# The second layer's two attentions of a six-block decoder: the maximum's split through PSUM, scores and exponentials by single heads in three banks, side work in four

## The chip, the cores and the metric

One core of one Trainium2 chip runs the whole program in one launch. The metric is the device time of that launch in microseconds (us); less is better. A core has five engines with queues of their own: TensorE (PE in the rows, and PEld for its weight loads), VectorE (DVE), ScalarE (ACT), GpSimd (POOL) and SyncE (SP), which issues most DMA transfers. They wait for one another by semaphores alone.

## The reference, cut to what matters

A decoder of two layers over x of 4 x 512 x 256 float32. Each layer is attention, cross attention over a context of 4 x 1601 x 128, and a feed-forward block, each on a layer norm of x and added to x. The change touches the second layer's first two blocks:

```python
# self attention: 16 heads of 16, q and k root-mean-square normed by head
scores = jnp.einsum('bhsd,bhtd->bhst', q, k) * scale
attn = jax.nn.softmax(scores, axis=-1)
out = jnp.einsum('bhst,bhtd->bhsd', attn, v)
...
# cross attention: a causal one over x itself, and one over the context
att = jnp.einsum('bhqd,bhkd->bhqk', q, k) * scale
att = jnp.where(causal[None, None], att, -jnp.inf)
y = jnp.einsum('bhqk,bhkd->bhqd', jax.nn.softmax(att, axis=-1), v)
attc = jnp.einsum('bhqd,bhkd->bhqk', qc, kc) * scale
y = y + jnp.einsum('bhqk,bhkd->bhqd', jax.nn.softmax(attc, axis=-1), vc)
```

## The kernel before

Six blocks run one after another. The self attention (tiles named `sa_`) and the cross attention (`xa_`) share the classes `Plan` and `Attention`. Work is cut into calls: one batch, one kind (self; own, the causal one; con, the one over the context) and a group of four heads. There are 16 calls of each kind. In the cross attention own and con alternate.

q and k are split into three bfloat16 parts by GpSimd, stored to DRAM, and loaded back stacked, so that 96 rows of a matmul give a float32-like product. A call has two passes over its scores.

The first pass finds the maximum of each query over the keys. A unit ("max", call, j) is one matmul (L1713, for the causal kind a second one with the mask, L1716) into one side bank of PSUM, and one reduce_max by VectorE (L1784) out of it. A call has 16 of them (self, own) or 64 (con, in four chunks of 400 or 401 keys). Then `dve_m3` reduces the chunks, negates, and splits the maximum into three bfloat16 parts in `m3`, in a chain of five small instructions of 128 x 16 elements (L1806, L1809, L1811, L1813, L1815), each of which waits for the one before by a semaphore. Four "turn" units transpose the parts (L1688), and ScalarE copies them as three more rows under q (L1848).

The second pass computes scores with keys on the partitions (`pe_scores`, L1731, 99 rows, the maximum already in), takes the exponential of them (`act_exp`, L1868), and multiplies by the values (`pe_values`, L1750), accumulating in bank 7. A pair is two heads of one tile of 128 keys; a call has 8 pairs (self, own) or 26 (con). Before, a pair has two banks of four, its two scores signal together, one exponential takes both heads (1024 elements), and the matmuls of pair p wait until the exponential of pair p-2 is done.

The side banks are 4, 5 and 6. Every unit that needs one (max, turn, out, the projections of the next batch, the output projection) takes the next of them in the order of `Plan`, `index[unit] % SIDES`, and waits until the unit that had it before was freed. `Plan` writes the order out: `beside` has the side units for each half of a pair, spread evenly over the places of a call. During a call the maxima of the calls after it are computed, so all engines go through one fixed order. While the second pass of batch b runs, `prep` makes q, k and v of batch b+1: matmuls on TensorE, copies out of PSUM on ScalarE and VectorE, the splits on GpSimd (L2308, L2310, L2313, L2315 in the cross attention).

Of the kernel before, what the change touches and what calls it, by code (L numbers as in the profile page):

```python
# [1611 lines left out]
class Attention:  # L1612
# [10 lines left out]

    PAIRS, SIDES, PROBS = 2, 3, 4
    SCALE = HD ** -0.5
    LINKS = 4

    def __init__(self, k, sb, sem, bank, plan, prep, project, y, also):
        self.k, self.bank, self.plan, self.prep, self.project, self.y, self.also = k, bank, plan, prep, project, y, also
        self.calls = plan.calls  # L1630
        self.part = [sb(f"at_part{i}", [P, TT, 4, 4]) for i in range(2)]
        self.mx, self.rest = sb("at_mx", [P, TT * 4]), sb("at_rest", [P, TT * 4])
        self.m3 = sb("at_m3", [P, TT * 4, 3], BF16)
        self.pr = sb("at_pr", [P, self.PROBS, 2, T])
        self.yT = sb("at_yT", [P, T])
        self.rec = sb("at_rec", [P, TT, 4])
        self.side_free = [sem(f"at_side_free{i}") for i in range(self.SIDES)]
        (self.side_full, self.s_m3, self.s_link, self.scored, self.weighed, self.summed, self.s_yT, self.s_rec,
         self.s_y, self.s_clean) = (sem(f"at_{x}") for x in (
             "side_full", "m3", "link", "scored", "weighed", "summed", "yT", "rec", "y", "clean"))  # L1640

    def side_bank(self, j):
        return self.bank[:, 4 + j % self.SIDES, :]

# [30 lines left out]
    def pe_unit(self, pe, unit):  # L1675
# [9 lines left out]
        elif what == "turn":  # L1685
            pe.wait_ge(self.s_m3, i + 1)
            for t in range(TT):
# [32 lines left out]
    def pe_scores(self, pe, c, s):  # L1720
        kt, pp = divmod(s, 2)
        at, kn = c.kind.tiles[kt]
        lo, hi = self.span(c, kt)
        pair = c.pair0 + s
        if kt == 0:
            self.freed(pe, ("turn", c.n, 2 * pp))
            self.freed(pe, ("turn", c.n, 2 * pp + 1))
        if pair >= self.PAIRS:
            pe.wait_ge(self.weighed, pair - self.PAIRS + 1)
        for a in range(2):  # L1730
            mm = pe.matmul(self.bank[0:kn, 2 * (pair % self.PAIRS) + a, 0:hi - lo],  # L1731
                           c.kind.k[c.u][0:Heads.FULL, 2 * pp + a, at:at + kn],
                           c.kind.q[c.u][0:Heads.FULL, 2 * pp + a, lo:hi], start=True, stop=True)
        if c.kind.causal:
            for a in range(2):
                mm = pe.matmul(self.bank[:, 2 * (pair % self.PAIRS) + a, 0:P], self.k.identb[:],
                               self.k.mask_kq[:], start=False, stop=True, skip_group_check=True)
        mm.then_inc(self.scored, 1)

    def pe_values(self, pe, c, kt):  # L1740
# [6 lines left out]
        pair = c.pair0 + 2 * kt  # L1747
        pe.wait_ge(self.weighed, pair + 2)
        for h in range(4):
# [28 lines left out]
    def dve_unit(self, dve, unit):  # L1778
        what, i, step = unit
        if what == "max":  # L1780
            c = self.calls[i]
            t, h, chunk, _, N = self.maximum_of(c, step)
            self.filled(dve, unit)
            self.free(dve.reduce_max(self.part[i % 2][:, t, h, chunk:chunk + 1],  # L1784
                                     self.side_bank(self.plan.index[unit])[:, 0:N], axis=AX), unit)
        elif what == "m3":
# [13 lines left out]

    def dve_m3(self, dve, c):
        n = c.n * self.LINKS
        self.freed(dve, ("max", c.n, c.kind.NM - 1))
        if c.n:
            self.filled(dve, ("turn", c.n - 1, 3))
        dve.reduce_max(self.mx[:], self.part[c.n % 2][:, :, :, 0:len(c.kind.chunks)].rearrange("p t h c -> p (t h) c"),  # L1806
                       axis=AX, negate=True).then_inc(self.s_link, 1)
        dve.wait_ge(self.s_link, n + 1)
        dve.tensor_copy(self.m3[:, :, 0], self.mx[:]).then_inc(self.s_link, 1)  # L1809
        dve.wait_ge(self.s_link, n + 2)  # L1810
        dve.tensor_tensor(self.rest[:], self.mx[:], self.m3[:, :, 0], ALU.subtract).then_inc(self.s_link, 1)  # L1811
        dve.wait_ge(self.s_link, n + 3)
        dve.tensor_copy(self.m3[:, :, 1], self.rest[:]).then_inc(self.s_link, 1)  # L1813
        dve.wait_ge(self.s_link, n + 4)
        dve.tensor_tensor(self.m3[:, :, 2], self.rest[:], self.m3[:, :, 1], ALU.subtract).then_inc(self.s_m3, 1)  # L1815

# [42 lines left out]
    def act_exp(self, act, c, s):  # L1859
# [3 lines left out]
        pair = c.pair0 + s  # L1863
        act.wait_ge(self.scored, pair + 1)
        if pair >= self.PROBS:
            act.wait_ge(self.summed, (pair - self.PROBS) // 2 + 1)
        r = 2 * (pair % self.PAIRS)
        act.activation(self.pr[0:kn, pair % self.PROBS, :, 0:hi - lo], self.bank[0:kn, r:r + 2, 0:hi - lo],  # L1868
                       ACT.Exp, scale=self.SCALE).then_inc(self.weighed, 1)

# [28 lines left out]
    def sp_load(self, sp, kind, b, g):  # L1899
# [3 lines left out]
        if before:  # L1903
            sp.wait_ge(self.scored, self.scored_until(before[-1]))
        kind.load(sp, b, g)
# [759 lines left out]
```

## Time and profile before

| what | value |
|---|---|
| time, median of 3 runs | 3258.19 us (3254.14 to 3261.97) |
| the profiled execution's own time | 3259.82 us |
| its span, first to last instruction | 3258.1 us |
| mean granted TensorE clock | 0.900 |
| PE, DVE, ACT, POOL busy | 82%, 59%, 38%, 15% of the span |
| self attention, loop over its calls | from about 1606 to 1925 us |
| cross attention, loop over its calls | from about 2005 to 3080 us |

Times in views are microseconds from the span's start. A row of a group gives the busy time, the mean duration in ns, and the engine's idle time just before the instructions, with who ended it. Matmuls overlap, and their ends are modelled; the time from one start to the next tells what one costs. The granted clock is 1.00 at TensorE's upper level of 2.4 GHz and 0.50 at its lower level of 1.2 GHz.

### The profile page before, as it was taken

Reading aid. Unit: us, or ns where it says so; the run is one execution under the profiler, and the core shown is the slowest. Engines: PE = TensorE matmul, PEld = TensorE weight load, DVE = VectorE, ACT = ScalarE, POOL = GpSimd, SP = SyncE. Lnnn points to the kernel's source line nnn. Section 1 sums busy time; section 2 is a strip of 40 time slices with the busy share of each in tenths; the row PEclk is TensorE's granted clock in tenths of the full one; section 3 lists DMA queues with packets and bytes.
Section 4 is the critical chain, followed back from the end, with each engine's and each line's share of the span. In section 5 each row is a group of like instructions: output and inputs, shape, how many; then the busy total and the mean of one; then the engine's idle time right before and its main releaser. Section 6 shows DMA issues by size and latency. Waiting matters only on the chain. (4 is left out here: it accounts for less than half of the span.)

```text
span 3258.1 us, 39551 instructions
## 1 busy us (share of the span) xinstructions
PE 2677.0 (82%) x14766; PEld 1504.8 (46%) x14766; DVE 1927.9 (59%) x3633; ACT 1234.0 (38%) x1847; POOL 502.3 (15%) x272
## 2 busy tenths in 40 slices
PE   4888888888689579994578976988988988999868
PEld 3555555555457468883223333333333333333336
DVE  5676766767434501114567744767766766777485
ACT  1232232322123012221255651555655654666630
POOL 3000000000000322222542126022023012100000
PEclk8899999899789689997689986899999999999989
DMA  1000000000100556651221205222221312211000
GB/s 41 13 18 15 12 18 9 18 15 12 49 21 21 188 156 191 192 168 55 68 74 53 78 35 138 61 70 71 48 70 30 100 34 66 79 33 28 1 28 26
DMA packets 130846, 195.84 MB, mean 60 GB/s; under 512 B 15740, under 2 KB 109576, under 8 KB 124808
## 3 DMA queue, kind: packets, MB, share of 16 engines
q1 hardware_dynamic: 122536, 183.57, 19.7%
q0 software_dynamic: 8160, 10.26, 1.8%
q8 instruction: 95, 1.56, 0.2%
q14 instruction: 55, 0.45, 0.0%
HBM read 138.26 MB, written 55.53 MB: 59 GB/s over the span
## 5 line engine op out<-in xcount | busy, mean ns | idle before, releaser
L1784 DVE TENSOR_REDUCE xa_at_part<-xa_bank 128x1 f32<-128x400 f32 (+5 forms) x1280 | 644.4, 552 | 267.1 <-PE xa_bank L1713 154.0
L1868 ACT ACTIVATE xa_at_pr<-xa_bank 128x1024 f32<-128x1024 f32 (+4 forms) x544 | 505.3, 947 | 308.3 <-PE xa_bank L1731 219.0
L1713 PE MATMUL xa_bank<-xa_con_k,xa_con_q 96*128 96x400 bf16 (+1 forms) x1024 | 312.3, 350 | 43.7 <-DVE xa_at_part L1784 34.9
L1713 PEld LDWEIGHTS xa_bank<-xa_con_k,xa_con_q 96*128 96x128 bf16 x1024 | 96.4, 98 | 352.9 <-DVE xa_at_part L1784 194.4
L1731 PE MATMUL xa_bank<-xa_con_q,xa_con_k 99*128 99x512 bf16 (+1 forms) x832 | 252.5, 386 | 1.8 <-ACT xa_con_q L1848 0.6
L1750 PE MATMUL xa_bank<-xa_at_pr,xa_con_V 128*17 128x512 f32 (+1 forms) x1664 | 224.1, 611 | 0.4 <-ACT xa_at_pr L1868 0.4
L1443 ACT ACTIVATE ex_hT<-ex_bank,ex_b 128x256 f32<-128x256 f32 x184 | 87.1, 473 | 294.3 <-PE ex_bank L1293 294.3
L1784 DVE TENSOR_REDUCE sa_at_part<-sa_bank 128x1 f32<-128x512 f32 x256 | 161.6, 683 | 61.3 <-PE sa_bank L1713 61.3
L1293 PE MATMUL ex_bank<-ex_xsT,ex_W 128*128 128x256 f32 x736 | 164.2, 382 | 0.9 <-DVE ex_xsT L1387 0.9
L1305 PE MATMUL ex_bank<-ex_W,ex_hT 128*128 128x256 f32 x736 | 162.7, 380 | 0.0
L1868 ACT ACTIVATE sa_at_pr<-sa_bank 128x1024 f32<-128x1024 f32 x128 | 129.0, 1022 | 64.0 <-PE sa_bank L1731 62.7
L1293 PEld LDWEIGHTS ex_bank<-ex_xsT,ex_W 128*128 128x128 f32 x736 | 141.2, 192 | 20.3 <-issue 1.2
L1305 PEld LDWEIGHTS ex_bank<-ex_W,ex_hT 128*128 128x128 f32 x736 | 138.4, 190 | 17.6
L2308 POOL TENSOR_TENSOR xa_parts<-xa_full,c_one 128x1536 bf16<-128x1536 f32 (+1 forms) x16 | 44.8, 2801 | 624.9 <-ACT xa_full L2289 614.7
L756 ACT ACTIVATE ga_sq<-ga_o 128x1024 f32<-128x1024 f32 x16 | 16.9, 1056 | 325.4 <-DVE ga_o L644 325.4
L549 DVE SCALAR_TENSOR_TENSOR ga_cv<-ga_bank,ga_taps,ga_cv 128x511 f32<-128x511 f32 (+2 forms) x192 | 134.0, 738 | 1.8
L1713 PE MATMUL sa_bank<-sa_sa_k,sa_sa_q 96*128 96x512 bf16 x256 | 94.8, 416 | 41.4 <-DMA sa_sa_k<-sa_k_parts 19.6
L1387 DVE COPY ex_xsT<-ex_bank 128x512 f32<-128x512 f32 x23 | 15.9, 692 | 178.5 <-PE ex_bank L1279 178.5
L385 PE MATMUL ga_bank<-ga_xT,ga_w 128*128 (+3 forms) x256 | 120.8, 614 | 0.8 <-DVE ga_small L561 0.8
L628 DVE TENSOR_TENSOR ga_Wm<-ga_bank,ga_Dm 128x1024 f32<-128x1024 f32 x96 | 113.3, 1217 | 3.4 <-PE ga_bank L440 3.3
L370 POOL COPY ga_Gn<-ga_G 96x128 bf16 x16 | 5.9, 368 | 694.0 <-PE ga_bank L416 693.6
L1242 POOL DMA_INDIRECT ex_sums<-ex_y,ex_xs x46 | 71.5, 1555 | 266.4 <-DVE ex_y L1397 266.4
(418 smaller groups left out, 4802.9 us busy)
## 6 DMA issues: line engine op xcount, KB each, us to landing
ex_W<-in_ex_w SPq DMA_DIRECT2D x46, 1024.0 KB, 7.1
con_k_parts<-xa_parts SPq DMA_DIRECT2D x24, 400.2 KB
xa_con_k<-con_k_parts SPq DMA_DIRECT2D x16, 600.4 KB, 7.9
ga_w<-in_ga_w SPq DMA_DIRECT2D x16, 448.0 KB
xa_con_k<-con_k_parts SPq DMA_DIRECT2D x16, 400.2 KB, 9.6
sa_q_parts<-sa_parts SPq DMA_DIRECT2D x48, 128.0 KB
sa_sa_q<-sa_q_parts SPq DMA_DIRECT2D x16, 384.0 KB, 3.8
own_q_parts<-xa_parts SPq DMA_DIRECT2D x48, 128.0 KB
```

Of the source, the lines that this page charges most:

```text
L385: mm = pe.matmul(bank[0:M, m, :], w[:, h, m * P:m * P + M], xT[:, h, bass.ds(b * T, T)], start=h == 0, stop=h == KD - 1)
L549: ins = dve.scalar_tensor_tensor(cv[0:M, m, lag:], bank[0:M, m, 0:T - lag], taps[0:M, m, KW - 1 - lag:KW - lag], cv[0:M, m, lag:], ALU.mul ...
L628: dve.tensor_tensor(Wm[:, cc], pair(cc), Dm[:, cc], ALU.mult).then_inc(s_Wm, 1)
L1242: pool.indirect_dma_start(sum_d, bass.IndirectOffsetOnAxis(ap=xs[j % 4][:, a, D:D + 1].bitcast(U32), axis=0), y[j % 2][:, a, :], None, com ...
L1293: mm = pe.matmul(bank[:, f % 4, 0:SLOT], W1[i][:, h, f * P:(f + 1) * P], xsT[u][:, h, :], start=h == 0, stop=h == KD - 1)
L1305: mm = pe.matmul(bank[:, 4 + a, 0:D], hT[u][:, f, a * P:(a + 1) * P], W2[i][:, f, :], start=f == 0, stop=f == FT - 1)
L1443: act.activation(hT[j % 2][:, f, :], bank[:, f % 4, 0:SLOT], ACT.Relu, bias=b1[j % 3][:, f:f + 1]).then_inc(s_hr, 1)
L1713: mm = pe.matmul(dst[:, 0:N], c.kind.q[c.u][0:Heads.ROWS, h, t * P:(t + 1) * P], c.kind.k[c.u][0:Heads.ROWS, h, at:at + N], start=True, st ...
L1731: mm = pe.matmul(self.bank[0:kn, 2 * (pair % self.PAIRS) + a, 0:hi - lo], c.kind.k[c.u][0:Heads.FULL, 2 * pp + a, at:at + kn], c.kind.q[c. ...
L1750: mm = pe.matmul(self.bank[h * SH:h * SH + HD + 1, 7, lo:hi], c.kind.V[c.b % 2][0:kn, kt, 4 * c.g + h, :], self.pr[0:kn, (pair + h // 2) % ...
L1784: self.free(dve.reduce_max(self.part[i % 2][:, t, h, chunk:chunk + 1], self.side_bank(self.plan.index[unit])[:, 0:N], axis=AX), unit)
L1868: act.activation(self.pr[0:kn, pair % self.PROBS, :, 0:hi - lo], self.bank[0:kn, r:r + 2, 0:hi - lo], ACT.Exp, scale=self.SCALE).then_inc( ...
```

## The change

Three things are changed, in both attentions.

The maximum's chain. `mx` and `rest`, the float32 tiles between its five steps, are no longer tiles of SBUF: they are columns 480 to 511 of the side bank that held the call's last max unit. That bank is freed by the chain's last step, not by its last reduce_max, and the turn units wait for that.

The scores. `PAIRS = 2` (two pairs, four banks) becomes `SCORES = 3`: banks 0, 1 and 2 hold one head each. Each head's matmul (with the causal kind's mask matmul right behind it) signals by itself, the exponential is one instruction per head (512 elements where it was 1024), and head number n waits until the exponential of head n-3 is done.

The side banks. `SIDES` goes from 3 to 4: banks 3, 4, 5 and 6.

```diff
-    PAIRS, SIDES, PROBS = 2, 3, 4
+    SCORES, SIDES, PROBS = 3, 4, 4
...
-        self.mx, self.rest = sb("at_mx", [P, TT * 4]), sb("at_rest", [P, TT * 4])
...
-        return self.bank[:, 4 + j % self.SIDES, :]
+        return self.bank[:, self.SCORES + j % self.SIDES, :]
...
-            pe.wait_ge(self.s_m3, i + 1)
+            self.freed(pe, ("max", i, self.calls[i].kind.NM - 1))
...
-        if pair >= self.PAIRS:
-            pe.wait_ge(self.weighed, pair - self.PAIRS + 1)
         for a in range(2):
-            mm = pe.matmul(self.bank[0:kn, 2 * (pair % self.PAIRS) + a, 0:hi - lo],
-                           c.kind.k[c.u][0:Heads.FULL, 2 * pp + a, at:at + kn],
+            one = 2 * pair + a
+            if one >= self.SCORES:
+                pe.wait_ge(self.weighed, one - self.SCORES + 1)
+            dst = self.bank[:, one % self.SCORES, :]
+            mm = pe.matmul(dst[0:kn, 0:hi - lo], c.kind.k[c.u][0:Heads.FULL, 2 * pp + a, at:at + kn],
                            c.kind.q[c.u][0:Heads.FULL, 2 * pp + a, lo:hi], start=True, stop=True)
-        if c.kind.causal:
-            for a in range(2):
-                mm = pe.matmul(self.bank[:, 2 * (pair % self.PAIRS) + a, 0:P], self.k.identb[:],
-                               self.k.mask_kq[:], start=False, stop=True, skip_group_check=True)
-        mm.then_inc(self.scored, 1)
+            if c.kind.causal:
+                mm = pe.matmul(dst[:, 0:P], self.k.identb[:], self.k.mask_kq[:], start=False, stop=True,
+                               skip_group_check=True)
+            mm.then_inc(self.scored, 1)
...
-        pe.wait_ge(self.weighed, pair + 2)
+        pe.wait_ge(self.weighed, 2 * pair + 4)
...
+            top = dve.reduce_max(self.part[i % 2][:, t, h, chunk:chunk + 1],
+                                 self.side_bank(self.plan.index[unit])[:, 0:N], axis=AX)
+            if step < c.kind.NM - 1:
+                self.free(top, unit)
+            else:
+                top.then_inc(self.s_link, 1)
...
     def dve_m3(self, dve, c):
+
         n = c.n * self.LINKS
-        self.freed(dve, ("max", c.n, c.kind.NM - 1))
+        last = "max", c.n, c.kind.NM - 1
+        mx, rest = (self.side_bank(self.plan.index[last])[:, 480 + 16 * i:496 + 16 * i] for i in range(2))
+        dve.wait_ge(self.s_link, n + 1)
...
-        dve.tensor_copy(self.m3[:, :, 0], self.mx[:]).then_inc(self.s_link, 1)
-        dve.wait_ge(self.s_link, n + 2)
-        dve.tensor_tensor(self.rest[:], self.mx[:], self.m3[:, :, 0], ALU.subtract).then_inc(self.s_link, 1)
+        dve.tensor_copy(self.m3[:, :, 0], mx).then_inc(self.s_link, 1)
         dve.wait_ge(self.s_link, n + 3)
-        dve.tensor_copy(self.m3[:, :, 1], self.rest[:]).then_inc(self.s_link, 1)
+        dve.tensor_tensor(rest, mx, self.m3[:, :, 0], ALU.subtract).then_inc(self.s_link, 1)
         dve.wait_ge(self.s_link, n + 4)
-        dve.tensor_tensor(self.m3[:, :, 2], self.rest[:], self.m3[:, :, 1], ALU.subtract).then_inc(self.s_m3, 1)
+        dve.tensor_copy(self.m3[:, :, 1], rest).then_inc(self.s_link, 1)
+        dve.wait_ge(self.s_link, n + 5)
+        self.free(dve.tensor_tensor(self.m3[:, :, 2], rest, self.m3[:, :, 1], ALU.subtract), last)
...
-        act.wait_ge(self.scored, pair + 1)
         if pair >= self.PROBS:
             act.wait_ge(self.summed, (pair - self.PROBS) // 2 + 1)
-        r = 2 * (pair % self.PAIRS)
-        act.activation(self.pr[0:kn, pair % self.PROBS, :, 0:hi - lo], self.bank[0:kn, r:r + 2, 0:hi - lo],
-                       ACT.Exp, scale=self.SCALE).then_inc(self.weighed, 1)
+        for a in range(2):
+            one = 2 * pair + a
+            act.wait_ge(self.scored, one + 1)
+            act.activation(self.pr[0:kn, pair % self.PROBS, a, 0:hi - lo], self.bank[0:kn, one % self.SCORES, 0:hi - lo],
+                           ACT.Exp, scale=self.SCALE).then_inc(self.weighed, 1)
```

On VectorE, in the last calls of the cross attention, the chain between two maxima stands like this before (`xa_at_part` has the maxima by chunk, `xa_at_m` the bfloat16 parts):

```order
L1784 TENSOR_REDUCE xa_at_part<-xa_bank 128x1 x5
L1806 TENSOR_REDUCE xa_at_mx<-xa_at_part 128x16
L1809 CAST xa_at_m<-xa_at_mx 128x16
L1811 TENSOR_TENSOR xa_at_rest<-xa_at_mx,xa_at_m 128x16
L1813 CAST xa_at_m<-xa_at_rest 128x16
L1815 TENSOR_TENSOR xa_at_m<-xa_at_rest,xa_at_m 128x16
```

And at the same place after:

```order
L1783 TENSOR_REDUCE xa_at_part<-xa_bank 128x1 x5
L1812 TENSOR_REDUCE xa_bank<-xa_at_part 128x16
L1815 CAST xa_at_m<-xa_bank 128x16
L1817 TENSOR_TENSOR xa_bank<-xa_bank,xa_at_m 128x16
L1819 CAST xa_at_m<-xa_bank 128x16
L1821 TENSOR_TENSOR xa_at_m<-xa_bank,xa_at_m 128x16
```

The five instructions stay in place and in size; what moved is where the float32 values lie, so that each of the last four reads one operand from PSUM, and none reads two from SBUF.

On ScalarE, from the last own call into the last con call (`xa_at_pr` has the exponentials, `xa_con_q` the copied maxima), before:

```order
L1868 ACTIVATE xa_at_pr<-xa_bank 128x2x256 x2
L1868 ACTIVATE xa_at_pr<-xa_bank 128x2x128
L1848 ACTIVATE xa_con_q<-xa_bank 3x512 x2
L1868 ACTIVATE xa_at_pr<-xa_bank 128x2x128
L1848 ACTIVATE xa_con_q<-xa_bank 3x512 x2
L1868 ACTIVATE xa_at_pr<-xa_bank 128x1024 x2
L1875 ACTIVATE xa_at_yT<-xa_bank 128x512
```

And after:

```order
L1875 ACTIVATE xa_at_pr<-xa_bank 128x256 x4
L1875 ACTIVATE xa_at_pr<-xa_bank 128x128 x2
L1854 ACTIVATE xa_con_q<-xa_bank 3x512 x2
L1875 ACTIVATE xa_at_pr<-xa_bank 128x128 x2
L1854 ACTIVATE xa_con_q<-xa_bank 3x512 x2
L1875 ACTIVATE xa_at_pr<-xa_bank 128x512 x4
L1882 ACTIVATE xa_at_yT<-xa_bank 128x512
```

Each exponential over two heads became two over one head, and the copies of the turns stay between the same pairs. On TensorE the order of scores, side units and values is the same in both, but for the causal kind, where the mask's matmul now stands behind each head's score and not behind both.

## Rows read from the trace of the kernel before

**Rows 1.** The page: the span, and busy time by engine.

```profile
span 3258.1 us, 39551 instructions
PE 2677.0 (82%) x14766; PEld 1504.8 (46%) x14766; DVE 1927.9 (59%) x3633; ACT 1234.0 (38%) x1847; POOL 502.3 (15%) x272
```

**Rows 2.** Windows: stretch, length, busy time (instructions) by engine, granted clock, DMA.

```profile
1606.42:1831.28 224.86, 189.38 (x989) 76.59 (x992) 158.75 (x274) 118.55 (x155) 78.90 (x33) 0.89 0.24 64
2556.72:2836.62 279.90, 250.45 (x1542) 100.84 (x1540) 198.32 (x401) 157.85 (x197) 49.40 (x17) 0.94 0.25 61
2836.62:2899.04 62.42, 58.40 (x384) 24.32 (x382) 45.22 (x97) 37.69 (x47) 0.00 (x0) 0.95 0.27 63
2952.33:3005.61 53.28, 51.12 (x359) 19.05 (x358) 42.88 (x94) 36.60 (x45) 0.00 (x0) 1.00 0.00 1
2757.40:2761.20 3.80, 1.03 (x8) 0.51 (x6) 3.66 (x5) 1.08 (x2) 3.72 (x2) 1.00 0.02 4
2761.20:2768.00 6.80, 5.93 (x35) 3.11 (x36) 1.56 (x6) 2.25 (x5) 3.30 (x2) 0.50 0.00 1
```

**Rows 3.** Windows of L1809, L1811, L1813, L1815 alone, a row each: VectorE's busy time.

```profile
1600.00:3060.00 1460.00, 22.20 (x48) 0.92 0.25 61
1600.00:3060.00 1460.00, 19.44 (x48) 0.92 0.25 61
1600.00:3060.00 1460.00, 44.33 (x48) 0.92 0.25 61
1600.00:3060.00 1460.00, 20.59 (x48) 0.92 0.25 61
```

**Rows 4.** Durations, minimum/median/maximum in ns, of four groups on VectorE.

```profile
L1813 DVE CAST xa_at_m<-xa_at_rest x32: 182/183/3080, 2006.9 to 3049.1; 128x16 bf16<-128x16 f32 x32
L1822 DVE RECIPROCAL xa_at_rec<-xa_bank x32: 241/248/258, 2061.0 to 3082.4; 128x16 f32<-128x16 f32 x32
L1826 DVE TENSOR_TENSOR xa_con_y<-xa_bank,xa_at_rec x16: 424/424/426, 2113.1 to 3082.7; 128x256 f32<-128x256 f32 x16
L1784 DVE TENSOR_REDUCE xa_at_part<-xa_bank x1280: 279/566/693, 1998.2 to 3047.9; 128x1 f32<-128x400 f32 x110, 128x1 f32<-128x401 f32 x36, 128x1 f32<-128x256 f32 x10, 128x1 f32<-128x128 f32 x9
```

**Rows 5.** Timeline of one chain: start, length, instruction, [idle before].

```profile
2758.78 0.17 DVE L1811 TENSOR_TENSOR xa_at_rest<-xa_at_mx,xa_at_m 128x16 f32<-128x16 f32 x1
2758.99 2.62 DVE L1813 CAST xa_at_m<-xa_at_rest 128x16 bf16<-128x16 f32 x1
2758.78 2.78 POOL L2313 TENSOR_TENSOR xa_parts<-xa_full,c_one 128x1536 bf16<-128x1536 f32 x1
2762.07 0.29 PE L1713 MATMUL xa_bank<-xa_own_k,xa_own_q 96*128 96x128 bf16 x1 [3.64 <-DVE xa_at_part L1784]
```

**Rows 6.** TensorE's waits, 2556.72 to 2836.62 us: total, times, longest.

```profile
PE xa_bank L1713 <- DVE xa_at_part L1784: 17.9, 9, 5.5
```

**Rows 7.** TensorE's waits, 2899.04 to 3005.61 us.

```profile
PE xa_bank L1713 <- DVE xa_at_part L1784: 1.7, 6, 0.3
PE xa_bank L1713 <- DVE xa_con_y L1826: 0.7, 2, 0.3
```

**Rows 8.** Groups of exponentials by shape.

```profile
L1868 ACT ACTIVATE xa_at_pr<-xa_bank 128x1024 f32<-128x1024 f32 x416 | 416.8, 1023 | 230.8 <-PE xa_bank L1731 204.4 <-PE xa_bank L1736 23.9
L1868 ACT ACTIVATE xa_at_pr<-xa_bank 128x512 f32<-128x512 f32 x32 | 19.0, 594 | 33.8 <-PE xa_bank L1736 33.8
```

**Rows 9.** Timeline of TensorE and ScalarE in a con call without preparation.

```profile
2970.70 0.60 PE L1731 MATMUL xa_bank<-xa_con_q,xa_con_k 99*128 99x512 bf16 x2
2971.48 0.59 PE L1731 MATMUL xa_bank<-xa_con_q,xa_con_k 99*128 99x512 bf16 x2
2971.34 1.94 ACT L1868 ACTIVATE xa_at_pr<-xa_bank 128x1024 f32<-128x1024 f32 x2 [0.84 <-PE xa_bank L1731]
2958.26 1.07 ACT L1848 ACTIVATE xa_own_q<-xa_bank 3x512 bf16<-3x512 f32 x2
```

More of the change, by code:

```diff
@@ L1612 @@
 class Attention:
-    PAIRS, SIDES, PROBS = 2, 3, 4
+    SCORES, SIDES, PROBS = 3, 4, 4
     SCALE = HD ** -0.5
-    LINKS = 4
+    LINKS = 5
     def __init__(self, k, sb, sem, bank, plan, prep, project, y, also):
@@ L1637, in __init__ @@
         self.side_free = [sem(f"at_side_free{i}") for i in range(self.SIDES)]
-        (self.side_full, self.s_m3, self.s_link, self.scored, self.weighed, self.summed, self.s_yT, self.s_rec,
+        (self.side_full, self.s_link, self.scored, self.weighed, self.summed, self.s_yT, self.s_rec,
          self.s_y, self.s_clean) = (sem(f"at_{x}") for x in (
-             "side_full", "m3", "link", "scored", "weighed", "summed", "yT", "rec", "y", "clean"))
+             "side_full", "link", "scored", "weighed", "summed", "yT", "rec", "y", "clean"))
     def side_bank(self, j):
-        return self.bank[:, 4 + j % self.SIDES, :]
+        return self.bank[:, self.SCORES + j % self.SIDES, :]
     def filled(self, eng, unit):
@@ L1783, in dve_unit @@
             self.filled(dve, unit)
-            self.free(dve.reduce_max(self.part[i % 2][:, t, h, chunk:chunk + 1],
-                                     self.side_bank(self.plan.index[unit])[:, 0:N], axis=AX), unit)
+            top = dve.reduce_max(self.part[i % 2][:, t, h, chunk:chunk + 1],
[4 more added lines that the diff above has]
+                top.then_inc(self.s_link, 1)
         elif what == "m3":
@@ L1802, in dve_m3 @@
         n = c.n * self.LINKS
-        self.freed(dve, ("max", c.n, c.kind.NM - 1))
+        last = "max", c.n, c.kind.NM - 1
+        mx, rest = (self.side_bank(self.plan.index[last])[:, 480 + 16 * i:496 + 16 * i] for i in range(2))
+        dve.wait_ge(self.s_link, n + 1)
         if c.n:
             self.filled(dve, ("turn", c.n - 1, 3))
-        dve.reduce_max(self.mx[:], self.part[c.n % 2][:, :, :, 0:len(c.kind.chunks)].rearrange("p t h c -> p (t h) c"),
+        dve.reduce_max(mx, self.part[c.n % 2][:, :, :, 0:len(c.kind.chunks)].rearrange("p t h c -> p (t h) c"),
                        axis=AX, negate=True).then_inc(self.s_link, 1)
-        dve.wait_ge(self.s_link, n + 1)
-        dve.tensor_copy(self.m3[:, :, 0], self.mx[:]).then_inc(self.s_link, 1)
         dve.wait_ge(self.s_link, n + 2)
-        dve.tensor_tensor(self.rest[:], self.mx[:], self.m3[:, :, 0], ALU.subtract).then_inc(self.s_link, 1)
+        dve.tensor_copy(self.m3[:, :, 0], mx).then_inc(self.s_link, 1)
         dve.wait_ge(self.s_link, n + 3)
-        dve.tensor_copy(self.m3[:, :, 1], self.rest[:]).then_inc(self.s_link, 1)
+        dve.tensor_tensor(rest, mx, self.m3[:, :, 0], ALU.subtract).then_inc(self.s_link, 1)
         dve.wait_ge(self.s_link, n + 4)
-        dve.tensor_tensor(self.m3[:, :, 2], self.rest[:], self.m3[:, :, 1], ALU.subtract).then_inc(self.s_m3, 1)
+        dve.tensor_copy(self.m3[:, :, 1], rest).then_inc(self.s_link, 1)
+        dve.wait_ge(self.s_link, n + 5)
+        self.free(dve.tensor_tensor(self.m3[:, :, 2], rest, self.m3[:, :, 1], ALU.subtract), last)
     def dve_out(self, dve, c, unit):
@@ L1903, in sp_load @@
         if before:
-            sp.wait_ge(self.scored, self.scored_until(before[-1]))
+            sp.wait_ge(self.scored, 2 * self.scored_until(before[-1]))
         kind.load(sp, b, g)
```

## The prediction, made before the changed kernel ran

> **What bounds the kernel now.** I read the page first, for the span and the engines [rows 1], then windows, to find a stretch where nothing disturbs the two attentions and one where something does. A pair of calls (own and con) without preparation of the next batch takes 53.28 us, TensorE busy for 51.12 of them at a clock of 1.00; VectorE is busy for 42.88, ScalarE for 36.60 [rows 2]. So TensorE sets the pace, VectorE is close behind, and ScalarE has room. A whole batch in the middle takes 279.90 us. The last batch has only the output projection beside its calls: 62.42 us for the pair with it, 53.28 for a pair without, so four pairs would take 62.42 + 3 x 53.28 = 222.3 us. The 57.6 us between are more than preparation's matmuls, and the batch's clock is 0.94, not 1.00 [rows 2].
>
> Next I read what VectorE's small instructions take. The four behind the first step of the maximum's chain cost 22.20 + 19.44 + 44.33 + 20.59 = 106.6 us over 48 chains [rows 3]. Their median is about 0.18 us, but one of them reaches 3.08 [rows 4]. 4 x 48 x 0.18 = 34.6, so 72.0 us are not work. The timeline of one chain shows what they are: a cast begins at 2758.99 and takes 2.62 us, to 2761.61; GpSimd's L2313 runs from 2758.78 to 2761.56 [rows 5]. The cast ends when GpSimd's instruction ends. Meanwhile the maxima fill their side banks, and TensorE waits 3.64 us for a reduce_max behind the chain [rows 5]. In a batch such waits are 17.9 us, the longest 5.5 [rows 6]; in two undisturbed pairs they are 1.7 [rows 7]. So nearly all of a chain's stall reaches TensorE. And it has a second price: TensorE works 1.03 us of the 3.80 of that stall, and the 6.80 us behind it run at a clock of 0.50 [rows 2].
>
> **The chain through PSUM.** It removes the stall if an instruction with an operand in PSUM isn't held by GpSimd. The rows speak for it: VectorE's instructions that read PSUM and write SBUF keep one duration throughout these stages, 241 to 258 ns, 424 to 426, and 279 to 693 by shape [rows 4], though GpSimd runs in the same stages, 49.40 us in a batch [rows 2]. A subtraction with one operand in PSUM and one in SBUF is among them (L1826).
>
> The Trainium skill (SBUF — State Buffer, "Who interferes with whom") says that VectorE and GpSimd share a port pair as an exclusive lock, taken by VectorE's copies and casts from SBUF to SBUF and, against a GpSimd instruction that reads SBUF, by a tensor_tensor with two SBUF inputs. By that rule all four stalled steps are freed, the same 72.0 us as by the rows.
>
> Of the 72.0 us, some was hidden by full banks, and the ordinary wait at a chain remains. The row on the batch gives 17.9 - 2 x 1.7 = 14.5 us for four pairs, three batches 43.5, and the rest of the 72 is in the self attention and the first chain of the cross attention. I take 68.
>
> **The clock.** A batch at 0.94 spends 2 x 0.06 x 279.90 = 33.6 us at the lower level; the pair with a projection has 2 x 0.05 x 62.42 = 6.2 without any stalled chain [rows 2]. That leaves 27.4 us at half speed, which cost 13.7. Preparation has idle spells of its own, so I take 10 of them, three times: 30. The self attention's loop, 224.86 us at 0.89, spends 49.5 us at the lower level, up to 24.7 lost; part is its start, before any chain. I take 9, and 2 for the cross attention's first calls. Together 41, between 0 (the clock falls all the same) and 3 x 13.7 + 24.7 = 65.8.
>
> **What a step costs from PSUM.** The trace before has no 16-element cast from PSUM. The nearest rows: the 16-element reciprocal out of PSUM, 0.25 against the cast's 0.18, gives +0.07 as the upper bound, 4 x 48 x 0.07 = 13.4 us; the lower bound is 0, because the add of 256 elements from PSUM takes 0.424, and a 128-element reduce out of it 0.279 [rows 4], hardly more than their elements. A reciprocal is the less alike of the two, so I take +0.03, 5 us. Nothing excludes this from the path, since TensorE waits at the chain. That the bank of the last maximum is kept to the chain's end costs nothing: the three other banks are filled meanwhile, as three were before.
>
> The Trainium skill (VectorE: DVE Perf Modes, "The TRN2 errata") gives a fixed 120 cycles out of PSUM against 58 out of SBUF, at 0.96 GHz. That speaks against this change: 65 ns for each of four steps, an estimated 12.4 us, near the upper bound.
>
> **Exponentials by single heads.** 544 + 128 = 672 instructions become 1344. A group's mean hides the overlap: two exponentials of 1024 elements in a row take 1.94 us, so the second adds 0.92; two 512-element copies take 1.07, so the second adds about 0.48 [rows 9], with 0.594 for one alone [rows 8]. A pair goes from 1.02 to 0.48 + 0.59 = 1.07, ScalarE's 34 pairs in 53.28 us from 36.60 to some 38.5 busy. ScalarE still has idle time between pairs (0.84 in the row), which hides it. By separate instructions (2 x 0.594 - 1.023 = 0.165 more) it would be 42.2 of 53.28, still hidden.
>
> **Three score banks.** Now the second score of a pair waits for the first exponential of the pair before. In the timeline [rows 9] a pair's second score starts 0.22 us behind the first (0.60 for two, 0.38 for one), at 2970.92, and the exponential 0.42 later, at 2971.34. So the first head's could start at 2971.12 and end at 2971.71; the next pair's second score starts at 2971.70 now. With the semaphore's way it comes about 0.08 late, where two side matmuls lie between, about half of 208 tiles of keys: 8 us. Where the copies of the turns hold ScalarE for 1.07 us between exponentials [rows 9], TensorE will wait longer: I take 0.6 in each con call, 0.3 in each self call, and 4 us in preparation: 10 + 5 + 4. Sum 27; the lower bound is 0, the upper 50, twice that.
>
> **Four side banks.** They pay in what TensorE still waits for VectorE's reduces without a stall: 1.7 + 0.7 us in two undisturbed pairs [rows 7], so 1.2 a pair and 19 for sixteen; I add 10 for the self calls and 12 for preparation, whose units share the banks. Waits too short to be listed come on top. Of some 45, six tenths are 27. So I put the two bank changes together at 0, between 40 gained and 40 lost.
>
> **Sum.** 3259.8 - 68 - 41 + 5 + 0 = 3155.8 for the profiled execution's own time. The median of the runs is 1.6 lower than that execution, so 3154.
>
> **Rivals.**
> - *Banks pay too.* As above, with the side banks' waits gone and shorter score-to-value paths: 3154 minus 35 to 60, around 3107. For it: TensorE waits for VectorE even in the undisturbed pair. Against: 51.12 of 53.28 us is busy, so under 2.2 us a pair can go.
> - *The clock does not come back, or the turns cost more.* 68 - 5 gained, 0 to 15 by the clock, 10 to 30 lost in new waits for ScalarE: 3190 to 3225, around 3210. For it: a projection alone already pulls the clock down.
> - *Slower: ScalarE becomes the gate.* If the second score of each pair waits for an exponential, the gain of 104 is used up at 104 / 672 = 0.155 us a pair. At 0.25 a pair it is 3154 + 168, less the 27 that already stand in the sum: 3295. It needs ScalarE to be behind in most pairs; it sits idle for 31% of the undisturbed pair, so this is unlikely.
> - *The stalls stay.* All four steps still write or read SBUF. If the write alone suffices to be held, only the order of banks changes: 3258 + 5, within 25. Against it are the three PSUM groups that never stretch [rows 4].
>
> **How the numbers follow.** The likeliest, stalls gone and most of the clock back with the banks about neutral, has 0.62, its own range 3125 to 3188. Banks that pay too: 0.12. The clock or the turns: 0.17. ScalarE as the gate: 0.05. Stalls that stay: 0.04. The range of 3102 to 3208 leaves out the last two and the far halves of two others. This kernel's measurement tells 0.2% (6.5 us) from no change. Faster: 0.62 + 0.12 + 0.17, and 0.01 of the stalls' case, 0.92; same: 0.02 of that case; slower: its last 0.01 and ScalarE's 0.05, 0.06.
>
> **What would show it.** In the changed kernel's trace the five steps of the chain take 0.17 to 0.26 us each, whatever GpSimd does; TensorE's waits for a reduce_max are all under 1 us; the cross attention's loop has a clock of 0.97 or more, a batch some 255 us, and the undisturbed pair 52 to 54. The exponentials number 1344, and ScalarE's share rises from 38% [rows 1] to between 40% and 43%. I am wrong if a cast still takes over 1 us, if the undisturbed pair is longer than 56 us, or if the batch's clock stays at 0.94.

## The result, and the profile after

The kernel after takes 3126.61 us in the median of 4 runs (3120.98 to 3127.68), beside 3256.16 for the one before (3253.94 to 3261.97): ratio 0.9596, 95% interval 0.9578 to 0.9614. The forecast was 3154, with a range of 3102 to 3208. The time fell, as forecast, and lies in the range. But two of the forecast's terms were wrong, in opposite directions.

The page, span and busy times, beside [rows 1]:

```profile
span 3125.3 us, 40223 instructions
PE 2613.7 (84%) x14766; PEld 1488.8 (48%) x14766; DVE 1854.4 (59%) x3633; ACT 1268.2 (41%) x2519; POOL 501.5 (16%) x272
```

The 672 exponentials more are ScalarE's. VectorE has the same 3633 instructions and 73.5 us less of busy time; 71.1 of it are the stalls, as the rows on the four steps show below. The windows of the stretches of [rows 2], in the order batch, pair with a projection, undisturbed pair, self attention's loop:

```profile
2269.80:2517.35 247.55, 237.18 (x1541) 97.63 (x1540) 182.74 (x401) 164.53 (x332) 49.13 (x17) 0.98 0.29 69
2702.98:2763.32 60.34, 57.03 (x383) 23.63 (x382) 45.07 (x98) 39.63 (x80) 0.00 (x0) 0.97 0.30 74
2815.84:2868.37 52.53, 51.29 (x360) 18.80 (x358) 42.65 (x95) 38.54 (x78) 0.00 (x0) 1.00 0.00 1
1602.39:1799.62 197.23, 178.25 (x988) 74.99 (x991) 138.43 (x274) 122.10 (x233) 78.75 (x33) 0.91 0.27 74
```

The batch is 32 us shorter with the same work, the undisturbed pair only 0.75. The four steps of the chain, L1815, L1817, L1819, L1821, beside [rows 3]:

```profile
1600.00:3060.00 1460.00, 8.94 (x48) 0.94 0.25 62
1600.00:3060.00 1460.00, 8.77 (x48) 0.94 0.25 62
1600.00:3060.00 1460.00, 8.91 (x48) 0.94 0.25 62
1600.00:3060.00 1460.00, 8.88 (x48) 0.94 0.25 62
```

106.6 us have become 35.5. The timeline of one chain, beside [rows 5], with a GpSimd subtraction that runs across all of it:

```profile
2320.06 3.10 POOL L2317 TENSOR_TENSOR xa_full<-xa_full,xa_parts 128x1536 f32<-128x1536 f32 x1
2321.80 0.23 DVE L1812 TENSOR_REDUCE xa_bank<-xa_at_part 128x16 f32<-128x64 f32 x1
2322.06 0.19 DVE L1815 CAST xa_at_m<-xa_bank 128x16 bf16<-128x16 f32 x1
2322.28 0.18 DVE L1817 TENSOR_TENSOR xa_bank<-xa_bank,xa_at_m 128x16 f32<-128x16 f32 x1
2322.50 0.19 DVE L1819 CAST xa_at_m<-xa_bank 128x16 bf16<-128x16 f32 x1
2322.72 0.18 DVE L1821 TENSOR_TENSOR xa_at_m<-xa_bank,xa_at_m 128x16 bf16<-128x16 f32 x1
2322.96 0.23 PE L1712 MATMUL xa_bank<-xa_own_k,xa_own_q 96*128 96x128 bf16 x1 [0.71 <-DVE xa_at_m L1821]
```

No step is held. But the last row is new: a maximum's matmul waits 0.71 us for L1821, the chain's last step, because its side bank is the one that the chain keeps.

And the waits of the weight loads (PEld) for VectorE's reduce_max in one batch: of before, then of after. This is the view that the prediction didn't read; it took PE's own rows [rows 6, 7].

```profile
PEld xa_bank L1713 <- DVE xa_at_part L1784: 59.2, 98, 5.8
```

```profile
PEld xa_bank L1712 <- DVE xa_at_part L1783: 6.0, 16, 0.9
```

A matmul of 0.34 us can hide a short wait of the next weight load from PE's own row: before, 98 loads waited, 59.2 us in all, and PE's row shows 9 waits with 17.9.

### The profile page after: what moved, and what is told of

It reads as the page before. It is cut to its first block and busy times, and to the rows that moved or that the text cites. A ratio compares the mean times of both kernels' runs of the same rounds, so it can differ in the third digit from the quotient of the medians.

```text
span 3125.3 us, 40223 instructions
## 1 busy us (share of the span) xinstructions
PE 2613.7 (84%) x14766; PEld 1488.8 (48%) x14766; DVE 1854.4 (59%) x3633; ACT 1268.2 (41%) x2519; POOL 501.5 (16%) x272
## 5 line engine op out<-in xcount | busy, mean ns | idle before, releaser
L1875 ACT ACTIVATE xa_at_pr<-xa_bank 128x512 f32<-128x512 f32 (+4 forms) x1088 | 533.8, 561 | 216.7 <-PE xa_bank L1732 147.5
L1712 PE MATMUL xa_bank<-xa_con_k,xa_con_q 96*128 96x400 bf16 (+1 forms) x1024 | 288.7, 341 | 7.1 <-DMA xa_con_k<-con_k_parts 3.3
L1732 PE MATMUL xa_bank<-xa_con_q,xa_con_k 99*128 99x512 bf16 (+1 forms) x832 | 264.7, 383 | 15.6 <-ACT xa_at_pr L1875 15.5
L1875 ACT ACTIVATE sa_at_pr<-sa_bank 128x512 f32<-128x512 f32 x256 | 136.3, 598 | 53.1 <-PE sa_bank L1732 52.4
L1305 PEld LDWEIGHTS ex_bank<-ex_W,ex_hT 128*128 128x128 f32 x736 | 138.1, 190 | 17.9
L1732 PEld LDWEIGHTS xa_bank<-xa_con_q,xa_con_k 99*128 99x128 bf16 (+1 forms) x832 | 78.7, 99 | 116.4 <-ACT xa_at_pr L1875 82.4
```

What stands on the lines that cost most here:

```text
L1305: mm = pe.matmul(bank[:, 4 + a, 0:D], hT[u][:, f, a * P:(a + 1) * P], W2[i][:, f, :], start=f == 0, stop=f == FT - 1)
L1712: mm = pe.matmul(dst[:, 0:N], c.kind.q[c.u][0:Heads.ROWS, h, t * P:(t + 1) * P], c.kind.k[c.u][0:Heads.ROWS, h, at:at + N], start=True, st ...
L1732: mm = pe.matmul(dst[0:kn, 0:hi - lo], c.kind.k[c.u][0:Heads.FULL, 2 * pp + a, at:at + kn], c.kind.q[c.u][0:Heads.FULL, 2 * pp + a, lo:hi] ...
L1875: act.activation(self.pr[0:kn, pair % self.PROBS, a, 0:hi - lo], self.bank[0:kn, one % self.SCORES, 0:hi - lo], ACT.Exp, scale=self.SCALE) ...
```

## The experiments

Each was timed in 5 rounds beside the kernel before; of rest_in_sbuf, 4 runs count. The intervals are some 5 us wide to each side, so two kernels less than about 7 us apart are not told apart. The loops are measured in the one profiled execution of each kernel, from the start of the first chain to that of the last (16 chains in the self attention, 32 in the cross attention); "seam" is from the one's last chain to the other's first.

| kernel | score, side banks; chain | us | ratio (95%) | self loop | seam | cross loop |
|---|---|---|---|---|---|---|
| before | 4, 3; SBUF | 3256.2 | | 305.0 | 93.7 | 1043.3 |
| chain_alone | 4, 3; PSUM | 3171.2 | 0.9717-0.9749 | 280.8 | 95.2 | 974.9 |
| four_score_banks | 4, 3; PSUM, single heads | 3170.2 | 0.9718-0.9755 | 285.3 | 94.0 | 977.0 |
| three_side_banks | 3, 3; PSUM | 3191.4 | 0.9776-0.9810 | 283.3 | 94.7 | 986.4 |
| spare_bank | 3, 3; bank of its own | 3180.9 | 0.9747-0.9774 | 279.0 | 94.5 | 983.9 |
| banks_alone | 3, 4; SBUF | 3202.0 | 0.9807-0.9837 | 295.6 | 94.5 | 993.5 |
| after | 3, 4; PSUM | 3126.6 | 0.9578-0.9614 | 275.3 | 97.2 | 936.5 |
| two_score_banks | 2, 5; PSUM | 3197.3 | 0.9794-0.9827 | 278.8 | 96.4 | 992.8 |

**The chain alone, the banks alone.** chain_alone is the kernel before with only the chain in PSUM; banks_alone is the one after with the chain back in SBUF, by these lines:

```diff
-        mx, rest = (self.side_bank(self.plan.index[last])[:, 480 + 16 * i:496 + 16 * i] for i in range(2))
+        self.mx, self.rest = sb("at_mx", [P, TT * 4]), sb("at_rest", [P, TT * 4])
```

> The kernel before with one part of the change: mx and rest lie in the last maximum's side bank; scores stay in two pairs of banks, side work in three. Theory 1 (GpSimd held the four small steps, each stall reached TensorE, and the clock fell behind it): all five steps take 0.17 to 0.24 us, 70 to 72 us of VectorE's time go, a middle batch falls from 279.9 us to 250 to 258, its clock rises from 0.94 to 0.97 or more, and the time is 3140 to 3160 us. Rival (the changed banks brought a good part, the clock with them): 3175 to 3195, the batch's clock at 0.95 or less.

> The changed kernel with mx and rest back in SBUF tiles: one head to a score bank, three of those, four side banks. Theory 1: the chain's steps reach 3 us and more again, a middle batch stays over 270 us, and the time is 3225 to 3250 us. Rival (banks brought a good part, and four side banks let TensorE run on while VectorE is held): the chains are as long, but TensorE's waits behind them shrink from 3.6 to under 2.5 us, and the time is 3180 to 3215.

chain_alone took 3171.19, missing 3140 to 3160 by 11; its batch and clock came as theory 1 has them. Batch and undisturbed pair:

```profile
2288.33:2545.44 257.11, 243.17 (x1542) 97.20 (x1540) 183.26 (x401) 157.74 (x197) 49.24 (x17) 0.98 0.28 66
2857.01:2911.14 54.13, 51.34 (x359) 19.07 (x358) 43.01 (x95) 36.63 (x45) 0.00 (x0) 1.00 0.00 1
```

TensorE's waits in that batch:

```profile
PEld xa_bank L1713 <- DVE xa_at_part L1784: 40.1, 94, 1.0
PE xa_bank L1713 <- DVE xa_at_m L1822: 2.7, 4, 1.0
PE xa_bank L1713 <- DVE xa_at_part L1784: 0.7, 2, 0.3
```

The stalls' wait of 17.9 us is down to 0.7, and the clock is back at 0.98. The whole execution has a span of 3164.4 us, 93.7 less than before, and this row on its page:

```profile
PE 2637.7 (83%) x14766; PEld 1486.2 (47%) x14766; DVE 1859.0 (59%) x3633; ACT 1232.7 (39%) x1847; POOL 501.6 (16%) x272
```

TensorE's busy time fell by 39.3 us for the same 14766 matmuls, its other time by 54.4. A wait for the chain's last step (L1822 here) has come in, and the undisturbed pair, which never had a stall, is 0.85 us longer than before. The weight loads still wait 94 times: three side banks are short, stalls or no stalls.

banks_alone took 3201.96. In its batch the stalls still reach TensorE:

```profile
2305.40:2568.38 262.98, 241.51 (x1542) 100.46 (x1540) 195.52 (x402) 164.42 (x332) 49.46 (x17) 0.96 0.27 65
```

```profile
PE xa_bank L1713 <- DVE xa_at_part L1784: 9.1, 3, 3.4
PE xa_bank L2235 <- DVE xa_at_part L1784: 3.8, 1, 3.8
```

At the maxima three waits are left of nine, 9.1 us of 17.9, and one of preparation's matmuls (L2235) waits 3.8 us too: the fourth bank covers a part of the stalls. The time fell in the range of the rival, not of my theory, though waits of 3.4 and 3.8 us are left where the rival has them under 2.5. By the ratios, on 3256, the chain alone gives 87 us and the banks alone 58, together 145, where both at once give 131.5: they overlap by some 13. And on top of chain_alone the banks still give 45, where the prediction had 0.

**Which bank pays, which costs.** Three side banks, or four score banks, in the kernel after, and for spare_bank the chain in the eighth bank, which three and three leave free, so that the last maximum's bank is freed by its reduce_max again:

```diff
-    SCORES, SIDES, PROBS = 3, 4, 4
+    SCORES, SIDES, PROBS = 3, 3, 4   # three_side_banks, spare_bank
+    SCORES, SIDES, PROBS = 4, 3, 4   # four_score_banks
...
+        mx, rest = (self.bank[:, 6, 480 + 16 * i:496 + 16 * i] for i in range(2))   # spare_bank
```

> The changed kernel with SIDES 3, its eighth bank left unused. If the fourth side bank took away TensorE's waits for reduce_max (none over 0.15 us are left in the changed kernel but 7.1 us of other waits), this is 20 to 35 us slower than the changed kernel, 3147 to 3162, with those waits back. If the gain of the banks lies in the exponentials by single heads, it is within 8 us of it, 3119 to 3135.

> The changed kernel with SCORES 4 and SIDES 3: single heads in four banks, three side banks. Against three score and three side banks this has the one score bank more. If the third score bank's loss shows in TensorE's 15.5 us of waits for ScalarE at the scores, those go and it is 10 to 20 us faster than three and three. If it cost nothing, both are the same within 5 us.

> The kernel of three score and three side banks, 3191.4 us, with mx and rest in columns of the eighth bank, which it leaves unused: the last maximum's bank is freed by its reduce_max again. If keeping that bank to the chain's end is what made three side banks dear (the pair without preparation went from 53.28 to 54.13 us with the chain alone, a wait of about 1 us for the chain's last step), the pair falls by 0.8 to 1.0 us, a self call by 0.2, and the time is 3168 to 3178. If the fourth side bank is worth its depth by itself, the time stays at 3184 or more.

- four_score_banks against chain_alone differs only in single signals and single exponentials: 3170.20 and 3171.19. No cost of the split is seen within the noise.
- three_side_banks against four_score_banks: the fourth score bank is worth 21.2 us by the medians, 18.6 by the ratios. TensorE's waits for exponentials in the loops of three_side_banks are 13.0 + 5.5 us; in four_score_banks no such wait is listed:

```profile
PE xa_bank L1732 <- ACT xa_at_pr L1875: 13.0, 36, 1.9
PE sa_bank L1732 <- ACT sa_at_pr L1875: 5.5, 5, 2.2
```

- spare_bank against three_side_banks: holding the bank costs 10.5 us with three side banks by the medians, but the intervals of the two ratios nearly touch (one begins at 0.9776, the other ends at 0.9774), and between the profiled executions it is 5.5 (spans 3185.2 and 3179.7). 3180.89 lies below the 3184 of the one theory and above the 3168 to 3178 of the other. The waits that vanish, in three_side_banks:

```profile
PE xa_bank L1712 <- DVE xa_at_m L1821: 11.3, 15, 1.2
PE sa_bank L1712 <- DVE sa_at_m L1821: 5.4, 8, 1.1
```

Part of them comes back as waits for the reduce_max; in the cross attention, of three_side_banks and of spare_bank:

```profile
PE xa_bank L1712 <- DVE xa_at_part L1783: 3.6, 12, 0.3
```

```profile
PE xa_bank L1712 <- DVE xa_at_part L1783: 11.1, 35, 0.5
```

- after against three_side_banks: the fourth side bank is worth 64.8 us, nearly twice the upper end of my 20 to 35. Up to 10.5 of it can be the held bank's; the other 54 or more are its depth. Where that is can be read from the weight loads' waits in the cross attention, of before, chain_alone, three_side_banks and after:

```profile
PEld xa_bank L1713 <- DVE xa_at_part L1784: 236.5, 424, 5.8
```

```profile
PEld xa_bank L1713 <- DVE xa_at_part L1784: 171.6, 405, 1.0
```

```profile
PEld xa_bank L1712 <- DVE xa_at_part L1783: 165.7, 397, 0.9
```

```profile
PEld xa_bank L1712 <- DVE xa_at_part L1783: 39.7, 102, 0.9
```

The chain took 65 us and few of the waits away; the fourth bank took 126 us and three waits of four. But those 126 us brought only 50 us of cross loop (986.4 to 936.5). The same view shows where much of the rest went: the same loads now stand longer without a wait that the profile names ("issue"), 72 us more, in three_side_banks and in after:

```profile
PEld xa_bank L1712 <- issue: 117.9, 158, 10.3
```

```profile
PEld xa_bank L1712 <- issue: 189.9, 242, 11.5
```

And most of the gain is no idle time of TensorE at all. From three_side_banks to after the span falls by 59.9 us, and TensorE's busy time by 43.3 (2657.0 to 2613.7) for the same 14766 matmuls. The page of three_side_banks:

```profile
PE 2657.0 (83%) x14766; PEld 1486.7 (47%) x14766; DVE 1859.2 (58%) x3633; ACT 1270.2 (40%) x2519; POOL 501.4 (16%) x272
```

So the busy share of TensorE's row is no bound for such a gain. The ends of matmuls are modelled in this row; that a late weight load counts as busy time there would fit, and isn't shown further.

**Is it GpSimd that holds the chain?** The kernel before, with GpSimd's splits of batches 1 to 3 cut to 64 columns (the rest of q and k isn't split, so those values are left out); and the kernel after, with `rest` back in SBUF:

```diff
+        C = 64 if n else T     # gpsimd_short, self attention
...
+                if n:
+                    cols = slice(cols.start, cols.start + 64)     # gpsimd_short, cross attention
...
-        mx, rest = (self.side_bank(self.plan.index[last])[:, 480 + 16 * i:496 + 16 * i] for i in range(2))
+        mx, rest = self.side_bank(self.plan.index[last])[:, 480:496], self.rest[:]     # rest_in_sbuf
```

> The kernel before, chain and banks untouched; GpSimd's splits of q, k and the context's k into bfloat16 parts cover 64 columns in batches 1 to 3 and not all (left out: the rest of these splits, which keep batch 0's values). If GpSimd held the small steps and nothing else did, the chains of these batches take 1.04 to 1.09 us though they lie in SBUF, a middle batch is 253 to 258 us, its clock 0.97 or more, and the time is 3145 to 3170. If PSUM itself made the chain short, the chains stay long and the time at 3240 or more.

> The changed kernel with rest alone back in an SBUF tile, mx in the bank. By the rule that a cast from SBUF to SBUF and a subtraction of two SBUF operands are held, the second and third step stay at 0.18 us whatever GpSimd does, though the third now writes float32 to SBUF; the fourth and fifth reach 2 to 4 us; the time is 3165 to 3200 us, since the fourth is held to the end of the same GpSimd instruction. If writing to SBUF is enough to be held, the third step is long as well.

gpsimd_short took 3172.43 (ratio 0.9722 to 0.9749), as chain_alone, and 2 above the 3145 to 3170 that I expected. The cast L1813 in its cross attention behind the first chain, with its operands in SBUF as ever, 31 times 0.183 (28.39 us before):

```profile
2010.00:3080.00 1070.00, 5.66 (x31) 0.96 0.23 57
```

So it is GpSimd's work that stretches the cast, and to take the stall away there is worth about what the chain in PSUM gave. rest_in_sbuf took 3143.80 (0.9632 to 0.9661), 17 slower than after; I had expected 3165 to 3200. Its chain shows which operands are held:

```profile
2168.89 0.19 DVE L1816 CAST xa_at_m<-xa_bank 128x16 bf16<-128x16 f32 x1
2169.11 0.17 DVE L1818 TENSOR_TENSOR xa_at_rest<-xa_bank,xa_at_m 128x16 f32<-128x16 f32 x1
2169.32 0.18 DVE L1820 CAST xa_at_m<-xa_at_rest 128x16 bf16<-128x16 f32 x1
2169.35 2.86 POOL L2321 TENSOR_TENSOR xa_parts<-xa_full,c_one 128x1601 bf16<-128x1601 f32 x1
2169.54 2.71 DVE L1822 TENSOR_TENSOR xa_at_m<-xa_at_rest,xa_at_m 128x16 bf16<-128x16 f32 x1
```

The two steps that read PSUM are never held, though both write SBUF. The subtraction of two SBUF operands is held to the end of GpSimd's instruction (2172.2), and the cast out of SBUF up to 1.18 or 2.07 in other chains. The 48 chains take 72.6 us together, from the first step's start to the fifth's end, beside 122.5 before and 51.8 after. As many of them are held (17 are longer than 1.3 us, 18 before), but each for less, and so it costs less than I expected.

**What is left.** Of the kernel after, three variations. The normalization behind the layer norm's statistics (L184) as an instruction with both tensors in SBUF; GpSimd's memsets of the rows of ones in k moved to VectorE; and the turns one place nearer to the last maximum.

```diff
-            dve.tensor_scalar(self.xn[:, t, :], self.k.x[:, b * TT + t, :], self.mv[:, t, 0:1],
-                              self.rstd[:, t:t + 1], ALU.subtract, ALU.mult)
+            dve.scalar_tensor_tensor(self.xn[:, t, :], self.k.x[:, b * TT + t, :], self.mv[:, t, 0:1],
+                                     bc(self.rstd[:, t:t + 1], [P, D]), ALU.subtract, ALU.mult)   # norm_two_inputs
...
-            pool.memset(self.k[u][self.ROWS:self.FULL], 1.0)
+            dve.memset(self.k[u][self.ROWS:self.FULL], 1.0)     # clears_on_vector
...
-    GAP, OUT = 4, 8
+    GAP, OUT = 3, 8     # turns_earlier
```

> The changed kernel with the two attentions' norms scaled by scalar_tensor_tensor, the reciprocal deviation broadcast as a second tensor input, where tensor_scalar stood. At the cross attention's start tensor_scalar is held for 5.60 us by a GpSimd memset, and TensorE waits 12.3 us in all. If two SBUF inputs are held only by a GpSimd instruction that reads SBUF, no instruction of that group there is over 0.6 us, and 3 to 6 us go, 3120 to 3124; at the self attention's start, where GpSimd multiplies, it stays at 4 to 5 us. If any GpSimd instruction holds them, nothing changes, 3126 within 4, or 1 us more for the slower form.

> The changed kernel, with the memsets of the rows of ones in k moved from GpSimd to VectorE, at the start of both attentions. In the changed kernel GpSimd clears for 16.5 us at the cross attention's start, and the splits of the first batch begin only behind that; TensorE's longest waits left are there (12.3 us for the normed x, 10.4 for the loaded keys, 9.0 for the copied projection, some 32 in all). Theory (what is left at the seam is GpSimd's queue, not the stalls of VectorE): the splits begin 8 to 13 us earlier and the time falls by as much, to 3113 to 3120. Rival (the seam is bound by the layer norm's chain and by the transfers, and the clears lie beside them): within 3 us of 3126.6. Slower: VectorE's own memsets take longer than 10 us and delay the projections' copies, 3130 or more.

> The changed kernel with the turns planned one place earlier behind the last maximum (GAP 3 where it was 4). It asks how near TensorE is to the chain's last step, by which the held bank is freed. In the changed kernel TensorE waits 7.9 us in 12 listed waits for that step. Theory (the held bank costs by the units queued behind it, which with four banks come later than the chain's end): up to 6 us slower, 3127 to 3133, TensorE's waits for the chain's last step over 10 us. Rival (the turns' copies by ScalarE are what is late): faster by 2 to 8 us, 3119 to 3125.

norm_two_inputs: 3126.79 (0.9584 to 0.9611), no change, where I had expected 3 to 6 us less. The stall itself is gone where GpSimd clears; L184 in the cross attention, of after and of this kernel:

```profile
L184 DVE TENSOR_SCALAR xa_ln_xn<-c_x,xa_ln_mv,xa_ln_rstd x16: 396/406/5601, 1909.3 to 2532.3; 128x256 f32<-128x256 f32 x16
```

```profile
L184 DVE SCALAR_TENSOR_TENSOR xa_ln_xn<-c_x,xa_ln_mv,xa_ln_rstd x16: 476/479/485, 1907.4 to 2531.0; 128x256 f32<-128x256 f32 x16
```

In the self attention, where GpSimd computes on tensors, one still takes 4.71 us. TensorE's wait for the normed x at the cross attention's start fell from 12.3 to 6.9 us, and brought nothing: GpSimd's clears (16.5 us for the context's k alone) still stand ahead of its first split, which begins 21.8 us behind the start of the clears, beside 22.0 in the kernel after.

clears_on_vector: 3122.17 (0.9576 to 0.9604), an interval that lies within that of after but for its edge; no gain is shown, and the 3113 to 3120 of the theory did not come. The first split begins at 1924.95 instead of 1928.34, 3.4 us earlier and not 8 to 13, and now waits for ScalarE's copy:

```profile
1924.95 2.75 POOL L2320 TENSOR_TENSOR xa_parts<-xa_full,c_one 128x1536 bf16<-128x1536 f32 x1 [15.42 <-ACT xa_full L2301]
```

So the clears were just ahead of the next limit, the copies, which is nearer to the rival. turns_earlier: 3129.56 (0.9599 to 0.9628), in the theory's 3127 to 3133 but not to be told from after, and not the rival's 3119 to 3125. TensorE's waits for L1821 in 1600 to 3000 us add up to 12.9 us, beside 12.2: they change from maxima to turns, and hardly grow. It settles nothing.

**Fewer score banks still.**

```diff
-    SCORES, SIDES, PROBS = 3, 4, 4
+    SCORES, SIDES, PROBS = 2, 5, 4
```

> The changed kernel with two score banks and five side banks. From four to three score banks cost 21 us with three side banks; from three to four side banks gave 65 in all. Theory (the second score of a pair now waits for the exponential of the same pair's place one pair before, and every score for the exponential two before it, so TensorE and ScalarE take turns): a score of 0.3 us, 0.42 until its exponential begins and 0.59 for it allow one score in 0.65 us and more, which makes a clean pair of calls of 68 heads last 53 to 58 us and more with the side work put between; I expect 3170 to 3260. Rival (side banks go on paying, as 54 us for the fourth's depth alone did): within 20 us of 3126.6. What tells them apart is the clean pair of calls, 52.5 us in the changed kernel, and TensorE's waits for the exponentials, 15.5 us there.

It took 3197.33, 71 more than after and in the theory's range. Its undisturbed pair, and TensorE's waits for exponentials in it:

```profile
2868.63:2926.03 57.40, 53.86 (x360) 18.67 (x356) 43.22 (x94) 39.70 (x78) 0.00 (x0) 1.00 0.01 1
```

```profile
PEld xa_bank L1732 <- ACT xa_at_pr L1875: 11.4, 27, 0.7
PE xa_bank L1732 <- ACT xa_at_pr L1875: 1.8, 8, 0.5
```

No wait for a reduce_max is listed there any more, and yet 57.40 us stand beside 52.53. Of the splits of seven banks that were timed, 3 and 4 is the best, and no kernel here is shown to be faster than the one after.

## Why the prediction came out as it did

- **The stalls: right in cause and size on VectorE.** 72.0 us of waiting were to go from the four steps; they went from 106.6 to 35.5, 71.1. How much of it reached the path is less sure: chain_alone's span is 93.7 us shorter, and 54.4 of that isn't TensorE's busy time, with the held bank's cost already in it; the forecast had 68. That an operand in PSUM suffices while the write goes to SBUF is shown by rest_in_sbuf, that GpSimd is the cause by gpsimd_short. The Trainium skill (SBUF — State Buffer, "Who interferes with whom") says which instructions share the port; the trace agrees in each of the three kinds seen: a cast out of SBUF held, a step with one PSUM operand free, and two SBUF inputs held by GpSimd's computing (2.71 and 4.71 us) but not by its memsets (0.48).
- **The clock: right, its size somewhat low by one reckoning.** A batch went from 0.94 to 0.98; 33.6 us at the lower level became 2 x 0.02 x 247.55 = 9.9. That gives back 11.8 a batch, beside 10. But only two of the three batches are like that; the first, by its windows, went from 0.87 (271.65 us) to 0.94 (233.98 us), which gives 21. The self loop went from 49.5 to 35.5 us at that level, 7 gained, where I took 9. In all some 52, beside 41. The other reckoning is the 39.3 us of busy time that chain_alone lost with the same matmuls, close to 41.
- **The price of a step out of PSUM: right to take it low.** The steps take 0.18 to 0.19 us, hardly more than their medians before (0.18), so the term of 5 us came out at 1 or less. The Trainium skill's figure (VectorE: DVE Perf Modes, "The TRN2 errata"), 65 ns a step, doesn't hold for these 16-element steps: 35.5 us over 192 of them is 0.185 each.
- **The held bank: wrong.** "That the bank of the last maximum is kept to the chain's end costs nothing: the three other banks are filled meanwhile, as three were before." It costs 5.5 us at three side banks by the spans and 10.5 by the medians, and the undisturbed pair of chain_alone, which had no stall to lose, is 0.85 us longer, with a wait of 1.0 for the chain's last step. The likely reason, which no run tests by itself: the banks were scarce already, as the loads waited 98 times a batch, and a chain of 1.1 us in a bank whose reduce_max took 0.57 comes on top. The chain alone gave 87 where the terms add up to 104; the held bank is 5 to 10 of the gap, and the rest, 7 to 12, stays without a name, beside a noise of some 7.
- **Single exponentials: right**, 1.0 us between the two kernels. **Three score banks: near**, 19 to 21 beside 27; TensorE's waits for exponentials, which the fourth score bank takes away, are 18.5 us in rows.
- **The side banks: the step that failed most.** "They pay in what TensorE still waits for VectorE's reduces without a stall: 1.7 + 0.7 us in two undisturbed pairs" came to 27 of some 45; measured is 64.8, or 54 to 59 without the held bank. I read PE's own waits, which list only what reaches beyond the modelled end of the matmul before. "Waits too short to be listed" were listed, one row on: 236.5 us, 424 times, for the weight loads. And I let TensorE's busy share bound the gain, 51.12 of 53.28 us, where 43.3 of the 59.9 us came out of the busy time. And I took the undisturbed pair as the measure, where the bank matters least: the pair gained 1.6 us (54.13 to 52.53), the batch 9.6 (257.11 to 247.55), of which a pair's share is 2.4; the units of preparation pass through the same banks.
- **Net.** The banks together gave 45, not 0 (64.8 for the side bank, less 21.2 for the score bank, and 1 for the split), and the chain 87, not 104: 27 better than forecast. That the miss is no larger is luck, as the two errors have opposite signs. The rival *Banks pay too* (3107) had the banks right, 45 within its 35 to 60, though the shorter score-to-value paths that it names are not shown; the measured 3126.6 lies nearer to it than to 3154. Its argument against, that under 2.2 us a pair can go, was true of the undisturbed pair alone. I gave it 0.12, too little.
- Right as well: the undisturbed pair (52.53, forecast 52 to 54), TensorE's waits for a reduce_max (none listed in the batch), 1344 exponentials, ScalarE at 41%, a clock of at least 0.97 in the batch and in the cross attention's loop, the five steps between 0.18 and 0.23. The batch itself came at 247.55 and not 255, for the reason above. *ScalarE becomes the gate* needed a bank less: two_score_banks shows it.

## What to carry to other kernels

Where small instructions of VectorE lie on the path and GpSimd works beside them, look at the spread of their durations; one operand in PSUM freed them here, and on these tiny tensors it cost almost nothing. But a PSUM bank lent to such a chain is a bank less for the ring that it belongs to. To price one bank more in a ring, count the weight loads' waits as well as the matmuls', in the stretch where most kinds of units pass through the ring, and don't take TensorE's busy share as a bound. Such waits are no time saved one for one: here 126 us of them went, 72 came back under another name, and the loop got 50 us shorter.

## What the runs showed of the hardware

- A memset by GpSimd holds a VectorE instruction with scalars and one SBUF tensor (5.60 us at the cross attention's start) as its computing does (4.65 us at the self attention's), but not one with two SBUF tensors (0.48); that form costs 0.07 us more each time (0.479 against 0.406).
- A stall of 2.6 us that reaches TensorE costs more than itself: the clock granted fell to 0.50 behind it [rows 2]. With the stalls gone the batch had some 24 us less at the lower level, worth 12 by the reckoning above, beside the wait itself of some 15.
